# A new order in an attention prologue, with the moments of all batches taken in it

## The edit

The moments of batches 1 to 7 move from the loop into the prologue, each as soon as its batch has landed, into the tables that the experts' normalisation uses later; GpSimd takes all their roots at once at the end of the prologue. In the loop GpSimd copies a batch's means and roots to the fixed tile meanroot at the start of a pass, and VectorE normalises in step (0, 0). In the prologue the first rotary sum and the first two splits move from GpSimd to VectorE; the turn of group 1 comes behind the first four maxima of group 0; the first scores come behind two maxima of group 1; and TensorE gets products whose result nothing reads (warm).

```diff
@@ -130,14 +130,11 @@
...
 
-        stats = sb("stats", [P, TB, 6], F32)
-        meanvar = sb("meanvar", [P, TB, 2], F32)
-        rstd = sb("rstd", [P, TB], F32)
-        vareps = sb("vareps", [P, TB], F32)
         neghalf = sb("neghalf", [P, NT], F32)
...
         mvareps = sb("mvareps", [P, NT], F32)
+        meanroot = sb("meanroot", [P, TB, 2], F32)
         mrstd = sb("mrstd", [P, NT], F32)
@@ -377,11 +374,13 @@
...
         consts_in = sem("consts_in")
-        x_in = sem("x_in")
+        x_in = [None] + [sem(f"x_in{b}") for b in range(1, B)]
         x_first_in = sem("x_first_in")
...
         meanvar_done = sem("meanvar_done")
+        ones_set = sem("ones_set")
+        scale_ready = sem("scale_ready")
         vareps_done = sem("vareps_done")
@@ -1356,7 +1355,7 @@
...
             for b in range(1, B):
-                sp.dma_start(X[:, b + 1], x_dram[b]).then_inc(x_in, 16)
+                sp.dma_start(X[:, b + 1], x_dram[b]).then_inc(x_in[b], 16)
             sp.dma_start(W1_in.rearrange("p (e f) -> p e f", e=E), d["w1"].rearrange("e p f -> p e f")).then_inc(weights_in, 16)
@@ -1541,25 +1540,41 @@
...
 
+            def warm(count):
+                for _ in range(count):
+                    pe.matmul(PS[:, SC0, :].rearrange("p (a n) -> p a n", a=TB), ones16[:], ones16[:].unsqueeze(1).broadcast_to([P, TB, P]), start=True, stop=True)
+            pe.wait_ge(ones_set, 1)
+            warm(30)
             pe.wait_ge(consts_in, 16 * N_LOADS)
...
             for t in range(TB):
+                warm(1)
                 prep_qkv(t, misc)
+            warm(14)
             to_rows(0, 0, misc)
-            to_rows(1, 1, misc)
+            warm(4)
             pe.wait_ge(misc_freed, misc.base + misc.n)
...
                     max_scores(0, 0, j, m, first=(j == 0 and m < 2))
+                    if m % 2 == 1:
+                        warm(2)
+                if j == 0:
+                    to_rows(1, 1, misc)
             shift_to_rows(0, 0, misc)
-            for j in range(2):
-                for m in range(HG):
-                    max_scores(1, 1, j, m)
+            for m in range(2):
+                max_scores(1, 1, 0, m)
+            warm(1)
             pe.wait_ge(misc_freed, misc.base + misc.n)
...
                 scores(0, 0, 0, p)
+            for j in range(2):
+                for m in range(2 if j == 0 else 0, HG):
+                    max_scores(1, 1, j, m)
             with pe.Fori(0, B - 1) as b:
@@ -1656,6 +1671,7 @@
...
                 split_hi(u, 0, u)
+            for u in range(2):
                 rows_out(u, u)
@@ -1675,20 +1691,40 @@
...
                 for t in range(TB):
-                    ins = nc.vector.bn_stats(stats[:, t, :], X[:, b + 1, t, :])
+                    ins = nc.vector.bn_stats(mstats[:, (b + 1) * TB + t, :], X[:, b + 1, t, :])
                 ins.then_inc(stats_done, 1)
                 dve.wait_ge(stats_done, b + 1)
-                dve.sem_inc(waited, 1)
                 for t in range(TB):
-                    ins = nc.vector.bn_aggr(meanvar[:, t, :], stats[:, t, :])
+                    ins = nc.vector.bn_aggr(mmeanvar[:, b * TB + t, :], mstats[:, (b + 1) * TB + t, :])
                 ins.then_inc(meanvar_done, 1)
 
+            def moments_ahead(b):
+                dve.wait_ge(x_in[b], 16)
+                moments(b)
             def normalise(b):
 
-                dve.wait_ge(rstd_done, b + 1)
+                dve.wait_ge(scale_ready, b + 1)
                 for t in range(TB):
-                    ins = nc.vector.tensor_scalar(XN[:, t, :], X[:, b + 1, t, :], meanvar[:, t, 0:1], rstd[:, t:t + 1], ALU.subtract, ALU.mult)
+                    ins = nc.vector.tensor_scalar(XN[:, t, :], X[:, b + 1, t, :], meanroot[:, t, 0:1], meanroot[:, t, 1:2], ALU.subtract, ALU.mult)
                 ins.then_inc(xhat_ready, 1)
+            def rotate_first():
+                dve.wait_ge(rope_ready, TB)
+                for rot, c0 in ((ROTQ, 0), (ROTK, C)):
+                    ins = nc.vector.tensor_tensor(rot.rearrange("p g t e -> p t g e"),
+                                                  rope_a[:, :, c0:c0 + C].rearrange("p t (g e) -> p t g e", g=NG),
+                                                  rope_b[:, :, c0:c0 + C].rearrange("p t (g e) -> p t g e", g=NG), ALU.add)
+                ins.then_inc(rot_ready, 1)
+            def split_lo_first(u, g):
+                dve.wait_ge(hi_ready, u + 1)
+                for rot, a, c0 in ((ROTQ, QA, 2 * HS), (ROTK, KA, HS)):
+                    ins = nc.vector.tensor_tensor(a[:, g, :, c0:c0 + HS], rot[:, g].rearrange("p t (i e) -> p (t i) e", e=HS),
+                                                  a[:, g, :, 0:HS], ALU.subtract)
+                ins.then_inc(split_ready, 1)
 
@@ -1739,8 +1775,6 @@
...
                             if (g, k) == (0, 0):
-                                moments(b + 1)
-                            if (g, k) == (0, 1):
                                 normalise(b + 1)
@@ -1784,13 +1818,20 @@
...
                 qkv_out(0, t)
+                moments_ahead(t + 1)
+            rotate_first()
+            moments_ahead(TB + 1)
+            split_lo_first(0, 0)
+            split_lo_first(1, 1)
+            moments_ahead(TB + 2)
             for j in range(TB):
...
                     maxima(0, 0, j, pair)
+                if j == 0:
+                    moments_ahead(TB + 3)
             for j in range(2):
...
                     maxima(1, 1, j, pair)
-            dve.wait_ge(x_in, 16 * (B - 1))
             with dve.Fori(0, B - 1) as b:
@@ -1812,13 +1853,17 @@
...
         def _(pool):
-            def rstd_of(b):
-                pool.wait_ge(meanvar_done, b + 1)
-                pool.sem_inc(waited, 1)
-                nc.gpsimd.tensor_scalar(vareps[:], meanvar[:, :, 1], EPS, None, ALU.add).then_inc(vareps_done, 1)
-                pool.wait_ge(vareps_done, b + 1)
-                nc.gpsimd.tensor_tensor(rstd[:], vareps[:], neghalf[:, 0:TB], ALU.pow).then_inc(rstd_done, 1)
+            def rstd_of(first, last):
+                n = slice(first * TB, last * TB)
+                pool.wait_ge(meanvar_done, last)
+                nc.gpsimd.tensor_scalar(mvareps[:, n], mmeanvar[:, n, 1], EPS, None, ALU.add).then_inc(vareps_done, 1)
+                pool.wait_ge(vareps_done, 1 if first == 0 else 2)
+                nc.gpsimd.tensor_tensor(mmeanvar[:, n, 1], mvareps[:, n], neghalf[:, n], ALU.pow).then_inc(rstd_done, 1)
+            def scale_of(b):
+                nc.gpsimd.tensor_copy(meanroot[:], mmeanvar[:, bass.ds(b * TB, TB), :]).then_inc(scale_ready, 1)
 
@@ -1885,6 +1930,8 @@
...
             def body(b, last):
+                if not last:
+                    scale_of(b + 1)
                 v_out(b, PRO_MISC + BODY_MISC * b - 3)
@@ -1892,8 +1939,6 @@
...
                             split_lo(u + 2, (g + 2) % NG)
-                        if g == 0 and k == 0 and not last:
-                            rstd_of(b + 1)
                         if g == 0 and k == 2 and not last:
@@ -1905,11 +1950,11 @@
...
 
+            nc.gpsimd.memset(ones16[:], 1.0).then_inc(ones_set, 1)
             nc.gpsimd.memset(neghalf[:], -0.5)
...
             nc.gpsimd.memset(onesE[:], 1.0)
-            nc.gpsimd.memset(ones16[:], 1.0)
             nc.gpsimd.memset(b1_in[:], 0.0).then_inc(bias_cleared, 1)
@@ -1918,15 +1963,16 @@
...
             nc.gpsimd.memset(VP[:, :, :, HS:HS + 1], 1.0).then_inc(init_done, 1)
-            rstd_of(0)
+            rstd_of(0, 1)
+            pool.wait_ge(rstd_done, 1)
+            scale_of(0)
             pool.wait_ge(init_done, N_INIT)
...
                 rope(0, t, False)
-            rotate(0, False)
-            split_lo(0, 0)
-            split_lo(1, 1)
+            rstd_of(1, B)
+            pool.wait_ge(rstd_done, 2)
             with pool.Fori(0, B - 1) as b:
```

## The program it belongs to

```python
x = x + attention(layernorm(x), Wq, bq, Wk, bk, Wv, bv, Wp, bp)   # this layer
x = x + experts(layernorm(x), ...)
x = x + gated_linear_attention(layernorm(x), ...)
x = x + experts(layernorm(x), ...)

def layernorm(x): return (x - mean(x)) / sqrt(var(x) + 1e-5)
def attention(x):                        # 16 heads of 8 channels
    q, k, v = rope(heads(x @ Wq + bq)), rope(heads(x @ Wk + bk)), heads(x @ Wv + bv)
    p = softmax(where(causal, q @ k.T / sqrt(8), -1e10))
    return merge(p @ v) @ Wp + bp
```

## Baseline

| | before |
|---|---|
| time, median of 3 (lowest to highest) | 1010.85 us (1009.72 to 1011.06) |
| the profiled execution: its own time / its span | 1000.4 us / 997.6 us |
| busy in the span: TensorE matmul | 789.4 us (79%) |
| VectorE | 603.4 us (60%) |
| ScalarE | 463.9 us (46%) |
| GpSimd | 488.4 us (49%) |

### Its profile

The page is one execution under the profiler, slowest core; times in us unless marked ns, Lnnn a source line. Parts: engine busy times, 40 slices in busy tenths (PEclk is TensorE's granted clock), DMA queues, the critical chain, the costliest instruction groups (busy, mean ns, idle before and its releaser), DMA issues.

```text
span 997.6 us, 21629 instructions
## 1 busy us (share of the span) xinstructions
PE 789.4 (79%) x6818; PEld 472.0 (47%) x6818; DVE 603.4 (60%) x2099; ACT 463.9 (46%) x882; POOL 488.4 (49%) x641
## 2 busy tenths in 40 slices
PE   3489898989898989888689946888899568699900
PEld 1133333333333333336289933567677545499800
DVE  2467777777777777636644423668787747344411
ACT  0166666666666666652044423656556311144400
POOL 6156565655565655344275333556643412555074
PEclk9999999999999999897989986989989769899955
DMA  9300000000000000004023410000000002124333
GB/s 283 91 2 1 1 0 0 0 0 0 0 0 0 0 0 0 1 1 134 11 62 79 69 50 11 12 14 15 13 3 2 1 11 75 38 73 70 67 84 86
DMA packets 41434, 33.88 MB, mean 34 GB/s; under 512 B 5184, under 2 KB 36176, under 8 KB 41376
## 3 DMA queue, kind: packets, MB, share of 16 engines
q1 hardware_dynamic: 36384, 22.87, 7.9%
q0 software_dynamic: 4992, 10.23, 5.3%
HBM read 20.76 MB, written 12.32 MB: 33 GB/s over the span
## 4 chain that ended last, share of the span: by engine, by line
PE 53%; DVE 17%; issue 11%; POOL 10%; ACT 6%; DMA 2%; DVEq 1%; SPq 1%; POOLq 0%; ACTq 0%
PE PS L1443 7%; POOL work L798 5%; PE PS L1428 4%; PE PS L1436 4%; DVE masked L1706 3%; PE PS L1472 3%; PE PS L533 2%; PE PS L534 2%; PE PS L535 2%; PE PS L554 2%; PE PS L536 2%; PE PS L556 2%; PE PS L555 2%; PE PS L1400 2%; PE PS L1452 2%
## 5 line engine op out<-in xcount | busy, mean ns | idle before, releaser
L1706 DVE CUSTOM_DVE_ANT_0 masked<-PS,later 128x384 f32<-128x384 f32 (+3 forms) x512 | 238.4, 489 | 102.1 <-PE PS L1428 98.2
L1618 ACT ACTIVATE PR<-PS 128x1024 f32<-128x1024 f32 (+3 forms) x256 | 178.2, 709 | 104.2 <-PE PS L1436 102.5
L1428 PE MATMUL PS<-KQ 24*128 24x384 f16 (+3 forms) x512 | 130.8, 316 | 25.1 <-DVE QA L1706 15.6
L1862 POOL TENSOR_SCALAR_AFFINE_SELECT PR<-PR 128x512 f32<-128x512 f32 x128 | 82.1, 641 | 123.4 <-ACT PR L1618 123.4
L791 POOL DMA_INDIRECT work<-rows_x,source_i x92 | 87.2, 948 | 106.0 <-DVE source_i L741 51.4
L751 DVE SCALAR_TENSOR_TENSOR HL<-PS,HH 128x512 f16<-128x512 f32 x92 | 63.6, 692 | 83.0 <-ACT HH L593 83.0
L1443 PE MATMUL PS<-PR,VP 128*32 128x512 f32 (+3 forms) x1024 | 98.3, 456 | 1.7 <-POOL PR L1862 1.7
L593 ACT ACTIVATE HH<-PS 128x512 f16<-128x512 f32 x92 | 54.9, 597 | 84.2 <-PE PS L536 84.2
L798 POOL DMA_INDIRECT work<-sorted_y,place_i x64 | 61.8, 966 | 63.4 <-DMA sorted_y<-work 47.4
L1436 PE MATMUL PS<-KQ 32*128 32x256 f16 (+3 forms) x512 | 80.1, 311 | 1.2 <-ACT PR L1618 1.1
L1428 PEld LDWEIGHTS PS<-KQ 24*128 24x128 f16 x512 | 38.8, 91 | 79.8 <-DVE QA L1706 76.6
(11 more groups left out here) (245 smaller groups left out, 1777.7 us busy)
## 6 DMA issues: line engine op xcount, KB each, us to landing
sorted_y<-work SPq DMA_DIRECT2D x22, 256.0 KB, 2.4
rows_x<-XH SPq DMA_DIRECT2D x16, 256.0 KB, 2.5
X<-in_x SPq DMA_DIRECT2D x8, 256.0 KB, 5.1
XH<-in_w SPq DMA_DIRECT2D x1, 2048.0 KB
out<-X SPq DMA_DIRECT2D x8, 256.0 KB, 2.3
work<-rows_x,source_i POOLq DMA_INDIRECT x92
work<-sorted_y,place_i POOLq DMA_INDIRECT x64, 2.5
ropecc<-in_rope_cos SPq DMA_DIRECT2D x1, 512.0 KB, 4.2
```

What stands on the lines that cost most here:

```text
L1428: pe.matmul(PS[:, MX0 + m % 2, 0:n], KQ[r, g, 1, k * P:(k + 1) * P], KQ[r, g, 0, 0:n], start=True, stop=True).then_inc(mx_ready, 1)
L1618: nc.scalar.activation(PR[:, k % 2, 2 * p:2 * p + 2, 0:n], PS[:, SC0 + 2 * p:SC0 + 2 * p + 2, 0:n], ACT.Exp, scale=SCALE).then_inc(exp_don ...
L1706: nc.vector.tensor_tensor_reduce(out=masked[:, m % 2, 0:n], in0=PS[:, MX0 + m % 2, 0:n], in1=later[:, T - n:T], scale=-1.0, scalar=BIG, op ...
L1862: nc.gpsimd.affine_select(out=pr, in_=pr, compare_op=ALU.is_ge, fill=0.0, base=0, pattern=[[0, HG], [1, P]], channel_multiplier=-1).then_i ...
```

## Forecast, written ahead of the run

The prologue was taken as a chain where each step counts in full, the loop as seven passes sharing one small saving: about 9, 0.5 and 3 us, together about 12.5, giving 998.5 us, between 992 and 1005.

## Timing with the edit

The kernel now needs 1.6% more time.

The changed kernel takes 1019.44 us (median of four runs, 1015.69 to 1028.34) against 1010.29 us of the kernel before in the same series (999.94 to 1011.06): a ratio of 1.0165, 95% interval 1.0101 to 1.0228. It is slower, by 1.0 to 2.3%.

A forecast was written before the change was run, and what follows sets the result against it.

The forecast's parts named there:

- the loop's term: Attention loop: normalisation, about 1.2 us, replaces moments costing some 1.7 us; 0.4 us gained in each of seven passes, 3 us.
- The strongest way to slower: VectorE stalls on unlanded prologue batches and GpSimd's copy each pass; 1 us a pass, no prologue gain: 1018 us; slower 0.05.
- The prologue's term: Prologue, ahead of the attention loop: steps off its waiting chain save about 9 us, another 0.5 from the faster first turn.
- The turn and copy of the second group: Prologue: both leave the path, so 3.7 us come off.
- The q/k/v products: Prologue: after thirty warm-up products on TensorE, four tiles gain about 0.4 us each, 1.6 us in the sum.
- The first turn: Prologue: it becomes faster, for another 0.5 us.
- The maxima of the first group: Prologue: warm TensorE closes about 2.5 us of gaps in both groups' maxima, moments take 1.2 back; 1.3 us net.
- the maxima of group 1: Prologue: the first exponentials wait behind them; with the scores ahead of most of these, about 2 us go.

## Afterwards

### Why the prediction was wrong

The prediction was 998.5 us, 12.5 under the kernel before; measured was 1019.44, 9 us over it.

**The step that failed** is the loop's term: it counted 0.4 us of gain in each of seven passes, for a normalisation in the place of the moments. Measured was a loss of 3.7 us a pass (53.5 against 49.8). The main cause is the place of VectorE's loop in its code, which comes in packets of some 8 KB, a piece of 128 instructions each. The prologue's additions push the loop back by 61 instructions, so that it lies in four pieces of 128 instructions and not three; on each branch back its head is fetched again, with 2.3 to 2.6 us in which VectorE does nothing. With 48 empty instructions ahead of the loop, which move it on into three pieces, and with the whole change left in, the kernel took 988.75 us against 1008.32 of the kernel before in that run's series (ratio 0.9814, 0.9726 to 0.9901). With 61 of them in the kernel before, so that its loop began where the changed one does, that kernel took 1034.41 us and its passes 53.4. The prediction read instructions only as durations; an instruction also takes room, and the diff moved them from the loop to a place ahead of it.

The Trainium skill, page "Runtime: NRT & Kernel Launch", section "Instruction fetch mechanics", states that a taken branch to code outside the two pages of code held at a time must wait for a fetch. The trace agrees in kind (2.32 us behind the loop's branch). It differs in size: the Trainium skill gives a refill of 16 KiB, 256 instructions; here the packets had some 8 KB and came every 128 instructions, and the measurement decides. What pages of code of 256 instructions would do is an estimate from the Trainium skill's figure and hangs on where they end, which no run here shows: with ends at 68, 324 and 580 the changed loop would lie in two and fetch nothing; with ends at 196, 452 and 708 it would lie in three and fetch, and so the rule would fit all six kernels profiled.

**The second part of the loss** is TensorE's clock. Around a stall TensorE was busy for 1.69 of 3 us, and then its granted clock was 0.52 for 7 us: eight products took 1.87 us where they had taken 0.99. Over the seven passes the granted clock was 0.92 to 0.93 in the three kernels with the stall and 0.98 in the three without, and TensorE was busy for 332 to 334 us against 317 to 318 with practically as many products. So some 14.5 of the 25.6 us that the loop lost are longer products. That is a reckoning from the traces; no run kept the stall and held the clock.

**The strongest way to slower** was put as VectorE stalling in the prologue on batches that had not landed and in each pass on GpSimd's copy, together 1018 us. GpSimd's copy takes 0.19 us and VectorE waited for it once, for 3.9 us in the prologue, for batch 0, where the root was waited for before. It cost the loop nothing. Nor did VectorE wait in the prologue for a batch that had not landed, but for batch 0, 1.2 us as before. That 1018 us lies near the measured 1019.44 is chance: another stall made the time longer.

**The prologue's term**, about 9.5 us, was right in its main parts and too large by a third: the first exponentials began 8.7 us earlier (40.86 against 49.55), of which 6.4 us were left at the residual sum in the first pass. The turn and copy of the second group left the chain as said: from the first group's turn to the first maxima it took 2.4 us (26.59 to 28.98) where it had taken 5.8 (28.17 to 33.95). Four parts differ. The q/k/v products gained nothing in three of four tiles: they took 1.62 to 1.66 us for two, as cold as before; only the fourth took 0.91. The first turn did gain its half microsecond (0.67 against 1.13 us), but the constants landed 0.8 us later (11.91 against 11.08). The maxima of the first group, where a warm TensorE was to gain 1.3 us net over both groups, took 10.4 us to the turn behind them (28.98 to 39.36) against 10.2 (33.95 to 44.12). And the maxima of group 1 that were put behind the first scores now stand in the chain at the start of the first pass (41.45 to 45.23 us): the first products with the values began 6.8 us behind the first exponentials (47.68) and not 4.5 (54.06 in the kernel before). That is where 2.3 of the 8.7 us went back. The clock is not what differs there: the eight products themselves took 1.86 us in both kernels.

**The loop's gain without the stall** can be read in the changed kernel with 48 empty instructions ahead of its loop: passes of 49.8 us, as before. So the 0.4 us a pass didn't show in that profile, where the clock fell three times in the seven passes of the loop. That profiled execution was also the slowest of its five (1000.79 us, the others 988.1 to 989.9), so it doesn't show where the rest of the 19.6 us between the medians (988.75 and 1008.32) comes from: its attention ended only 5.7 us earlier than that of the kernel before (419.6 against 425.3). Some 10 us of spread that lie behind the attention may be part of that difference.

### What to carry to other kernels

Work that is moved from a loop to a place ahead of it changes where the loop lies in its engine's code. After such a change read the packets of the instruction queues and the "issue" time behind the loop's branch, before the change itself is judged. Here a few dozen empty instructions took 31 us off one kernel (1019.4 to 988.8 us) and put 26 us on the other (1008.3 to 1034.4 us); an engine that stalls for a moment at the head of a pass can also take TensorE's clock with it.

### What the runs showed of the hardware

- A loop of 302 to 310 instructions on VectorE ran without a fetch when it lay in three pieces of 128 instructions (21 or 22 packets in the whole run), and was fetched at each of its six branches back, five packets at a time, when it lay in four (51 packets). This held in all six profiles.
- TensorE ran thirty unread products in 9.34 us, to 10.4 us. The first products behind the wait of 1.6 us were still fast (the turn 0.67 us, against 1.13 without them), but from 13.4 to 20.2 us the granted clock was 0.50, and the q/k/v products took 1.62 to 1.66 us for two (0.84 in the loop). Here the clock won ahead of the wait did not last through the products behind it.
- GpSimd's power of 28 elements for each partition took 4.83 us, where that of 4 takes 1.05 us.
